# Two adapter matmuls of the up projection in half the columns, and the first tile's adapter part placed later

### What does this kernel compute?

```python
def lora_add(base, inp, A, B):
    Ab = A[layer_idx][lora_indices]
    Bb = B[layer_idx][lora_indices]
    t = jnp.einsum('bri,bni->bnr', Ab, inp)
    return base + jnp.einsum('bor,bnr->bno', Bb, t) * SCALE
gate = lora_add(jnp.einsum('bnh,fh->bnf', x, W_gate), x, A_gate, B_gate)
up = lora_add(jnp.einsum('bnh,fh->bnf', x, W_up), x, A_up, B_up)
act = jax.nn.silu(gate) * up
down = lora_add(jnp.einsum('bnf,hf->bnh', act, W_down), act, A_down, B_down)
```

### What was edited?

The matmuls that finish tile 0 move: those of the first half from before piece 4 of "h" to before piece 6, those of the second half from behind P6 of tile 1 to behind its P7. Tile 0's adapter rows get a tile of their own (`b_first`, in the memory of `t_neg`), so `b_w` for tile 1 is filled earlier. From the third tile (f = 2) on, the adapter rows of up lie in `b_w` by columns: one slot has the rows of the first batch of both halves, the other those of the second. For that, GpSimd's queue moves rows within `t_up` once a block (six transfers, and then six that clear the rows left), VectorE makes `t_neg` as a difference, and each load of adapter rows but a block's first has 18 transfers in place of 12. P7 then has two up matmuls of 256 columns in place of one of 512, P4 two of 256 in place of two of 512, and q2 and q4 of the half tile two of 256 in place of one of 512.

```diff
-            ("ta", 0, 7): a_part(1, 2) + [("lora_b",), ("t sum", 0), ("make", 3)] + forms("t1", 2)
+            ("ta", 0, 7): a_part(1, 2) + [("lora_b", 0), ("t sum", 0), ("make", 3)] + forms("t1", 2)
...
-            ("g", 1, "p1"): [("t high", 1)] + forms("t3", 1) + [("t low", 1)] + forms("t3", 2, 3),
-            ("r", 1): [("result", 1)],
-            ("g", 1, "p3"): [("t neg",)]}
+            ("g", 1, "p1"): [("t high", 1), ("t low", 1)] + forms("t3", 1, 2) + [("lora_b", 1)] + forms("t3", 3),
+            ("r", 1): [("result", 1), ("t neg",)]}
...
-            if o == KQ:
+            if o == KQ + 2:
                 order += [("r", s, 0)]
...
-        order += [("g", s, 1, u) for u in PRODUCTS[:3]] + [("r", s, 1)]
-        order += [("g", s, 1, u) for u in PRODUCTS[3:5]] + [("td", s, 0)] + [("g", s, 1, u) for u in PRODUCTS[5:]]
+        order += [("g", s, 1, u) for u in PRODUCTS[:5]] + [("r", s, 1), ("g", s, 1, "p2"), ("td", s, 0), ("g", s, 1, "p4")]
...
+                b_first = t_neg[:, :].rearrange("p (a n) -> p a n", n=P)
...
+            def t_up_move(s):
+                pool.wait_ge(pe_done, done["g", s, 1, "p4"])
+                for half in (1, 0):
+                    for q in range(3):
+                        pool.dma_start(t_rows(half, q, half, 1 - half), t_rows(half, q, 1 - half, 1 - half)
+                                       ).then_inc(t_moved, 16)
+
+            def t_up_clear(s):
+                pool.wait_ge(t_moved, 16 * (12 * s + 6))
+                for half in (1, 0):
+                    for q in range(3):
+                        pool.dma_start(t_rows(half, q, 1 - half, 1 - half), t_rows(half, q, 1 - half, half)
+                                       ).then_inc(t_moved, 16)
...
+                        if kp == 0 and name == "b21":
+                            t_up_move(s)
+                        elif kp == 0 and name == "t3":
+                            t_up_clear(s)
                         store_entry((s, kp, name))
...
                 elif u == "p3":
+                    if f == 2:
+                        dve.wait_ge(t_moved, 16 * 12 * (s + 1))
+                        sub(t_neg[:, :], t_up[0][:, :], t_up[1][:, :]).then_inc(t_neg_ready, 1)
...
+                def by_batch(bank, t):
+                    return [(bank[:, b * S:(b + 1) * S], b_w[:, 2 * b + 1, :], t[:, b * S:(b + 1) * S]) for b in range(2)]
...
+                if f == 1:
+                    up0, up1 = (x_ps[:, :], b_w[:, 1, :], t_up[0][:, :]), (x_ps[:, :], b_w[:, 3, :], t_up[1][:, :])
+                    loras = {"p7": [up1], "p4": [up0, (x_ps[:, :], b_w[:, 3, :], t_neg[:, :])]}
+                else:
+                    loras = {"p7": by_batch(x_ps, t_up[1]), "p4": by_batch(x_ps, t_neg),
+                             "q2": [gate0(z_ps)] + by_batch(z_ps, t_up[0]), "q4": [gate1(y_ps)] + by_batch(y_ps, t_up[1])}
...
+                        if f == 1 and u == "p3":
+                            pe.wait_ge(t_ready, 4 * s + 4)
...
+                        if f == 2 and u == "p7":
+                            pe.wait_ge(t_moved, 16 * 12 * (s + 1))
+                        elif f == 2 and u == "p4":
+                            pe.wait_ge(t_neg_ready, 2 * s + 2)
```

More of the change, by code:

```diff
@@ L77, in first_tile_steps @@
             ("ta", 1, 3): a_part(1, 6),
+            ("h", 1, 5): [("make4", 0), ("make4", 1)] + forms("t4", 0),
             ("r", 0): [("result", 0)],
-            ("h", 1, 5): [("make4", 0), ("make4", 1)] + forms("t4", 0),
             ("h", 1, 6): [("make4", 2), ("make4", 3)] + forms("t4", 1, 2, 3),
             ("ta", 1, 7): [("t sum", 1)] + forms("t3", 0) + [("t own", 1)],
-            ("g", 1, "p1"): [("t high", 1)] + forms("t3", 1) + [("t low", 1)] + forms("t3", 2, 3),
-            ("r", 1): [("result", 1)],
-            ("g", 1, "p3"): [("t neg",)]}
+            ("g", 1, "p1"): [("t high", 1), ("t low", 1)] + forms("t3", 1, 2) + [("lora_b", 1)] + forms("t3", 3),
+            ("r", 1): [("result", 1), ("t neg",)]}
 def first_stage_order():
@@ L343, in build @@
         ta_low, ta_sum, ta_own, t_hi = (sem(n) for n in ("ta_low", "ta_sum", "ta_own", "t_hi"))
-        t_ready, t_neg_ready = sem("t_ready"), sem("t_neg_ready")
+        t_ready, t_neg_ready, t_moved = sem("t_ready"), sem("t_neg_ready"), sem("t_moved")
         copied, c_made, silu_made, a_made = sem("copied"), sem("c_made"), sem("silu_made"), sem("a_made")
@@ L366, in silu_count @@
         def silu_count(s, f, half):
-            return s * (PAIRS * 2 + 2) + 2 * f + (1 + half if f in (0, PAIRS) else 2 - half)
+            turn = {(0, 1): 3, (1, 1): 2}.get((f, half), 2 * f + (1 + half if f in (0, PAIRS) else 2 - half))
+            return s * (PAIRS * 2 + 2) + turn
         a_count = silu_count
@@ L635, in load_b_gu, with t_rows @@
             def load_b_gu(adapter, c):
+                tile = b_in[c % 2][:, :, :].rearrange("p (x g) n -> p x g n", g=2)
+                cols = slice(2 * P * c, 2 * P * (c + 1))
                 for q in range(3):
                     for b in range(4):
[L638 to L641, removed]
+                        half, row = b // 2, b % 2
+                        src = b_gu[ds(adapter[b], 1), :, :, cols].rearrange("a r g n -> (a r) g n")
+                        at_row = [slice(q * R2 + i * RANK, q * R2 + (i + 1) * RANK) for i in (row, half)]
+                        if c == 0 or row == half:
+                            pool.dma_start(tile[at_row[0], half, :, :], src).then_inc(b_loaded[c % 2], 16)
+                            continue
+                        for g, slot in enumerate((half, row)):
+                            pool.dma_start(tile[at_row[g], slot, g, :], src[:, g, :]).then_inc(b_loaded[c % 2], 16)
+            def t_rows(half, q, b, cols):
+                r = q * R2 + b * RANK
+                return t_up[half][r:r + RANK, cols * S:(cols + 1) * S]
+            def t_up_move(s):
[10 more added lines that the diff above has]
+                                       ).then_inc(t_moved, 16)
             def load_a_down(adapter):
@@ L822, in lora_b @@
                 c = f // 2
-                act.wait_ge(b_loaded[c % 2], 16 * 12 * b_turn(s, c))
+                act.wait_ge(b_loaded[c % 2], 16 * (18 * b_turn(s, c) - 6 * (s + 1) * (c % 2 == 0)))
                 if f > 1:
                     act.wait_ge(pe_done, done["g", s, f - 1, "p4"])
[L826 to L830, removed]
+                else:
+                    act.wait_ge(pe_done, done["h", s, 0, 0])
+                copy((b_w if f else b_first)[:, :, :], b_in[c % 2][:, :, f % 2 * P:(f % 2 + 1) * P]).then_inc(bw_h, 1)
             def prep(key):
@@ L890, in t_gu_neg @@
             def t_gu_neg(s):
+                act.wait_ge(pe_done, done["r", s, 1])
                 act.wait_ge(t_ready, 4 * s + 4)
@@ L894, in first_result @@
             def first_result(s, half):
-                if half:
-                    lora_b(s, 1)
                 act.wait_ge(pe_done, done["r", s, half])
[L898 to L901, removed]
+                nc.scalar.activation(g1[:, :], first_bank(0, half)[:, :], ACT.Silu).then_inc(silu_made, 1)
                 act.wait_ge(form_l, form_count(s, *(("t3", KQ - 1) if half else ("t1", 1))))
@@ L978, in evict @@
                 elif u == "p2":
-                    act.wait_ge(a_made, a_count(s, f - 1, 0))
+                    act.wait_ge(a_made, a_count(s, f - 1, int(f == 1)))
                     nc.scalar.activation(g1[:, :], ps[3 * (f % 2) + 2][:, :], ACT.Silu).then_inc(silu_made, 1)
@@ L1052, in _ @@
                     elif kind == "lora_b":
-                        lora_b(s, 0)
+                        lora_b(s, *args)
                     elif kind == "t sum":
@@ L1152, in lora_b @@
                 dve.wait_ge(bw_h, s * FT + f + 1)
-                q = slice(R2, 2 * R2)
-                sub(b_w[q, :, :], b_in[f // 2 % 2][q, :, f % 2 * P:(f % 2 + 1) * P], b_w[q, :, :]).then_inc(bw_l, 1)
+                q, tile = slice(R2, 2 * R2), b_w if f else b_first
+                sub(tile[q, :, :], b_in[f // 2 % 2][q, :, f % 2 * P:(f % 2 + 1) * P], tile[q, :, :]).then_inc(bw_l, 1)
             def raw_in(g, name):
@@ L1231, in first_result @@
                 dve.wait_ge(silu_made, silu_count(s, 0, half))
-                mult(a32[:, half, :], (g1, g2)[half][:, :], first_bank(1, half)[:, :]).then_inc(a_made, 1)
+                mult(a32[:, half, :], g1[:, :], first_bank(1, half)[:, :]).then_inc(a_made, 1)
                 operand_lo((s, 0, ("b11", "b12")[half]), a32[:, half, :])
@@ L1273, in evict @@
                 elif u == "p3":
+                    if f == 2:
+                        dve.wait_ge(t_moved, 16 * 12 * (s + 1))
+                        sub(t_neg[:, :], t_up[0][:, :], t_up[1][:, :]).then_inc(t_neg_ready, 1)
                     dve.wait_ge(pe_done, done[key])
                     dve.wait_ge(copied, copy_count(s, f, "p6"))
-                    dve.wait_ge(a_made, a_count(s, f - 1, int(f == 1)))
```

(25 more changed lines are left out.)

### What does the profiler show before the change?

How to read it: one execution, slowest core, us unless ns; L and a number is a source line. 1 busy time by engine, 2 the same in 40 slices (tenths; PEclk the granted TensorE clock), 3 DMA queues, 4 the chain that set the end, 5 groups by cost and what they waited for, 6 DMA issues and landing times.

```text
span 1598.2 us, 23033 instructions
## 1 busy us (share of the span) xinstructions
PE 1557.8 (97%) x7508; PEld 1308.6 (82%) x7508; DVE 1219.1 (76%) x2134; ACT 803.0 (50%) x1478; POOL 355.3 (22%) x677
## 2 busy tenths in 40 slices
PE   6999998999999999999999989999999999999999
PEld 6999976888888888878888868888888888778887
DVE  8999877676666666688888877767666666788886
ACT  8999855444444444443334464444444444433332
POOL 0000131222222222253410012222212123543100
PEclk9999999999999999999999999999999999999999
DMA  9999853444444444698593724443444445996653
GB/s 371 373 363 364 302 177 125 139 138 155 143 136 155 155 155 155 224 352 270 182 370 111 239 83 155 155 144 122 151 151 143 133 152 175 337 343 209 224 192 118
DMA packets 137350, 325.24 MB, mean 204 GB/s; under 512 B 20112, under 2 KB 43792, under 8 KB 137232
## 3 DMA queue, kind: packets, MB, share of 16 engines
q0 software_dynamic: 56608, 175.81, 33.2%
q1 hardware_dynamic: 76016, 139.57, 25.8%
q10 hardware_dynamic: 4608, 8.39, 1.4%
HBM read 233.51 MB, written 90.18 MB: 203 GB/s over the span
## 4 chain that ended last, share of the span: by engine, by line
PE 90%; DVE 6%; issue 2%; ACT 1%; DMA 1%; POOL 0%; SPq 0%; DVEq 0%; POOLq 0%; ACTq 0%
PE ps L1447 60%; PE ps L1443 27%; PE ps L1571 2%; DVE acc L1088 1%; DVE op_b L1085 1%; DVE lo L1085 1%; DVE raw L1085 0%; DMA b_in<-in_b_gu 0%; DVE fx L1085 0%; DMA x_scratch<-x_out 0%; DMA ident_sb<-in_ident 0%; ACT t_gate L751 0%; POOL b_in L639 0%; DVE g L1088 0%; DVE raw L1088 0%
## 5 line engine op out<-in xcount | busy, mean ns | idle before, releaser
L1447 PE MATMUL ps<-op_b,hi 128*128 128x512 f32 x1616 | 500.8, 391 | 4.7 <-ACT ps L751 4.7
L1085 DVE TENSOR_TENSOR lo<-raw,hi 128x512 fp32r<-128x512 f32 (+2 forms) x640 | 332.7, 529 | 132.5 <-ACT hi L751 130.5
L751 ACT ACTIVATE hi<-raw 128x512 fp32r<-128x512 f32 (+1 forms) x592 | 304.5, 518 | 213.3 <-PE ps L1447 175.3
L1447 PEld LDWEIGHTS ps<-op_b,hi 128*128 128x128 f32 x1616 | 304.9, 189 | 70.4 <-ACT ps L751 5.6
L1447 PE MATMUL ps<-op_b,lo 128*128 128x512 f32 x808 | 316.8, 392 | 0.0
L1447 PE MATMUL ps<-op_d,hi 128*128 128x512 f32 x800 | 248.8, 392 | 8.5 <-DVE acc L1088 8.3
L1443 PE MATMUL ps<-op_b,hi 128*128 128x512 f32 x816 | 254.5, 393 | 0.0
L626 POOL DMA_DIRECT2D operand_scratch<-ot x140 | 75.7, 541 | 640.7 <-DVE ot L1085 605.7
L1088 DVE TENSOR_TENSOR acc<-acc,ps 128x512 f32<-128x512 f32 x248 | 169.7, 684 | 54.1 <-PE ps L1447 47.5
L1447 PEld LDWEIGHTS ps<-op_d,hi 128*128 128x128 f32 x800 | 147.8, 188 | 44.5 <-DVE acc L1088 14.3
L1443 PEld LDWEIGHTS ps<-op_b,hi 128*128 128x128 f32 x816 | 154.3, 189 | 33.7
(11 more groups left out here) (120 smaller groups left out, 2220.5 us busy)
## 6 DMA issues: line engine op xcount, KB each, us to landing
operand_scratch<-ot POOLq DMA_DIRECT2D x140, 512.0 KB, 3.9
op_d<-operand_scratch POOLq DMA_DIRECT2D x140, 512.0 KB, 10.8
raw<-in_wgu SPq DMA_DIRECT2D x168, 256.0 KB, 4.3
m_raw<-in_mask SPq DMA_DIRECT2D x64, 512.0 KB, 5.5
raw<-in_wd SPq DMA_DIRECT2D x160, 128.0 KB, 4.4
w_in<-in_w SPq DMA_DIRECT2D x32, 512.0 KB, 6.3
b_in<-in_b_gu POOLq DMA_DIRECT2D x264, 32.0 KB, 2.4
x_scratch<-x_out POOLq DMA_DIRECT2D x32, 256.0 KB, 4.8
```

The lines of the kernel that those rows point to most:

```text
L751: return nc.scalar.activation(o, i, ACT.Copy)
L1085: return nc.vector.tensor_tensor(o, a, b, ALU.subtract)
L1447: return mm(dst, weight, v, start=False, stop=stop, skip_group_check=True)
```

### What were the times without the change?

| | before |
|---|---|
| median of 3 runs (lowest, highest) | 1600.77 us (1599.63, 1600.84) |
| the profiled execution's own time | 1599.98 us |
| its span in the profile | 1598.2 us |
| TensorE busy | 1557.8 us, 97% of the span |
| VectorE busy | 1219.1 us, 76% |
| ScalarE busy | 803.0 us, 50% |
| GpSimd busy | 355.3 us, 22% |
| share of TensorE in the chain that ended last | 90% |
| twelve loads of adapter rows in tile 1 of the first block, to issue | 6.62 us |
| such a load (`b_in`, 32 KB), from issue to landing, median | 2.4 us |

### What happened to the run time?

New time over old: 0.9976, so close to no change.

| | before | after |
|---|---|---|
| median (lowest, highest), 20 runs each | 1601.27 us (1599.48, 1604.20) | 1597.83 us (1594.07, 1599.60) |
| ratio, 95% interval | | 0.9976 [0.9969, 0.9982] |
| the profiled execution's own time | 1599.98 us | 1594.07 us |
| its span | 1598.2 us | 1592.4 us |
| TensorE busy | 1557.8 us | 1549.6 us |

The change is worth 3.4 us, a quarter of the 13.4 us forecast. The profiled execution of after was the shortest of its twenty, so its 5.8 us are on the high side; a second trace of the same kernel stands further down.

The account below looks back on a forecast made before the run. TensorE was taken to set the pace where the change acts. Matmuls -6.5 us, waits -5.5, clock -1.5, no transfer wait and 0.03 four times for the last half tile summed to -13.4 us: 1587.5 us, range 1581 to 1594.

Parts of the forecast that it names:

- a better start of the two blocks: First tiles of both blocks: shorter TensorE waits, -5.5 us, and less slow or idle time by the clock, -1.5 us.
- The step that failed: Start of each block: of TensorE's waits for t_up (9.4 us) and b_w (1.5), half is given back, -5.5 us kept.
- That waits would come back elsewhere: Start of the blocks: with VectorE busy 28.2 of 35 us, TensorE reaches P6 early and waits longer for P1's copy.
- The clock term: Start of the blocks: granted clock 0.90, about 3.5 us slow or idle; shorter waits give -1.5 us over both blocks.
- The term for the matmuls: From the third tile: P7 +0.03, P4 -0.20, so -0.17 us a tile; 19 tiles in two blocks give -6.5 us.
- The transfers: Moving t_up behind P4 of the second tile: about 11.5 us, P7's adapter part some 14 us after P4, no wait.
- the way in which the forecast saw it ending slower: Whole kernel: dearer small matmuls, waits that only move and late transfers together give 1607 us; chance of slower 0.03.
- the matmuls bound by their weight loads: Slower case, small matmuls of the tiles: weight loads of 0.19 us make a tile 0.07 us dearer, +2.7 us.
- the late transfers: Slower case, start of the blocks: the t_up transfers come late by 2 us in each block.
- Its third piece: Slower case, start of the blocks: TensorE's waits only move; no separate size given.

### Why was the prediction wrong?

The forecast was 1587.5 us: -6.5 us for the matmuls of the later tiles, -7.0 for a better start of the two blocks, nothing for the new transfers. Measured were 1597.8 us, 3.4 under before.

**The main cause: the start of the blocks lost where 7 us of gain had been forecast.** The change puts tile 0's second adapter part behind P7 of tile 1, and the first part of the down adapter, which reads the result, behind P2. So only one product, P2 (about 3 us), lies between them, where P3 and P7 did before. From the start of the part's last matmul to the reader's first, 5.6 us went by on VectorE and ScalarE, and VectorE came to the result only 3.4 us behind that matmul's start, after work that stood ahead of it in its order. TensorE waited 2.2 us in each block, 4.4 us in all, and in one trace the four matmuls behind the first such wait took 1.77 us instead of 1.08, at the lower clock level. With the part put back behind P6 and its reader ahead of P2, and all else as changed, the kernel took 1589.8 us against 1597.1 for the whole change on the same chip: 7.3 us.

**The step that failed** was "the waits for t_up and b_w should mostly go ... I give half of the 10.9 us back and keep -5.5". The waits did go, from 10.9 us to none in the trace. But the forecast followed the moved parts only back to what they wait for. It did not look forward to who reads the second part's result, nor at what TensorE meets where the parts had stood. New waits took their place: 4.4 us for that result, 3.7 us for ScalarE's copy of P5 and 6.9 us (0.4 before) for the adapter's A weights, which VectorE prepares. With the wait for the copy of P1 these are 18.3 us, against 16.0 before. The waits for the A weights belong to the first part's later place: with that part alone put back they went, and 5.5 us for t_up stood in their place. The order alone, without the new layout, took 1606.1 us where before took 1600.3.

**That waits would come back elsewhere was foreseen, but in the wrong place and too small.** The forecast let the early TensorE wait 5.5 us longer for the copy of P1, behind a busy VectorE. That wait shrank (4.7 before, 3.3 after), while the new ones above came to 14.6 us; one of them is the copy of P5. ScalarE starts it 5.7 us behind the start of P1's copy (5.2 before: the filling of `b_w` now stands ahead of it), so it had been late already, but covered by the part behind P6 and the part's own wait for t_up. With the part moved the time stays empty: from P6's first matmul to P3's TensorE took 5.68 us in block 1 with the part put back there, and 5.68 us without.

**The clock term, -1.5 us, fell with it.** The granted clock between 225 and 260 us was 0.90 before and 0.90 after, and from 225 us to the third tile 0.92 and 0.88. At the two starts TensorE had five waits of 2 us or more before and has six after, and stretches at the lower level follow some of them. In the trace of the order without the layout the clock over the start of either block was 0.92, where before had 0.95.

**The term for the matmuls was right in its mechanism and too small.** It counted -0.17 us a tile; the stretches from the third tile on lost 4.45 and 4.41 us, which is 0.233 us for each of the 19 tiles. The forecast took 0.13 us for a matmul of 256 columns from one distance in a timeline; a pair starts and ends in 0.24 us, as long as one matmul of 512. The Trainium skill, in "TensorE: Matmul & The Clock Gate", section "Wait — 56ns, not 53.3ns?", gives the distance at the high level as the columns over 2.4 GHz and about 2.5 ns more, 215.7 ns for 512 columns; for 256 that makes 109 ns, an estimate from it. The trace agrees that a pair costs about one wide matmul, and is some 5 to 10% above both (0.12 and 0.23 us a matmul). With this layout alone the kernel took 1592.5 us against 1600.3.

**The transfers were judged rightly.** The two times six issues took 2.9 us each, and a transfer landed 1.7 us after its issue (median; 3.2 at most); P7's adapter part came some 3 us after the last of them had landed and did not wait. Of the way in which the forecast saw it ending slower, the matmuls bound by their weight loads and the late transfers did not come about. Its third piece, that the waits only move, did.

**Open.** Whether the rest of the new order is a gain is not settled: with only the second part and its reader put back the kernel took 0.9930 [0.9913, 0.9946] of before, with the layout alone 0.9950 [0.9933, 0.9966]. How the 7.3 us divide is shown in part: in one block 2.65 us are the wait and the part's own matmuls. What the later place of tile 0's first part is worth by itself is not settled: putting it back gave 1595.2 us, 0.9969 [0.9957, 0.9980], against 0.9976 [0.9969, 0.9982] for the whole change. With the down adapter's part put behind P4 instead the kernel took 1593.3 us: the 2.2 us wait went, and a wait of 1.4 us in P4 came for an operand that ScalarE makes after the same late result.

### What carries over to other kernels?

When an instruction is moved on an engine that works in order, look in both directions: at what it waits for, and at how long the chain to its reader is on the other engines, against the work that is left between the two. A wait on the busy engine can be a place where other work is free; work taken out of it must be paid somewhere else, and the wait remains if it has a cause of its own. Where a change has two parts that touch different stretches, cut the span at a few fixed instructions: here that told a gain of 8.9 us from a loss of 4 in one trace, and runs of each part alone bore both out (7.8 us faster, 5.8 us slower).

### What did the runs show of the hardware?

Where TensorE falls to the lower level is not the same in two executions of one kernel. In the first trace of the whole change the first part of the down adapter in block 1 took 2.05 us for its four matmuls behind a wait of 2.2 us (granted clock 0.57 from 955.6 to 959.5 us); in the second it took 1.17 behind the same wait, and there the slow matmuls (a distance of 0.43 us in place of 0.23) stood in P3, behind the wait of 2.65 us (0.68 from 946.5 to 950.5 us). With the second part put back behind P6, matmuls ran at 0.43 us in P3 of block 1 (0.62 from 942.5 to 946.6 us) after waits of only 0.9, 0.8 and 1.2 us. The start of block 0 took 66.9 and 69.0 us in these two traces of the whole change, and its runs spread from 1594.07 to 1599.60 us. A difference of 2 us between two single traces of such a stretch is therefore no evidence by itself, while the stretches from the third tile to the half tile agreed within 0.05 us in all traces with the same layout.
